# The second attention's row maxima by masked 32-row products four at a time, and one more transform level as additions in the ternary feed-forward

**Profiler page.** One profiled execution on the slowest core, in us unless ns is written; L12 is line 12 of the kernel. 1 busy time (PEld: TensorE's weight loads), 2 busy tenths in 40 slices (PEclk: granted clock), 3 DMA queues, 4 the chain that ended last, 5 costly groups with the idle time before them and its releaser, 6 DMA issues. The chain is left out here.

```text
span 2342.4 us, 35447 instructions
## 1 busy us (share of the span) xinstructions
PE 2002.7 (85%) x12000; PEld 776.3 (33%) x12000; DVE 1519.6 (65%) x2412; ACT 1272.8 (54%) x1901; POOL 1344.5 (57%) x887
## 2 busy tenths in 40 slices
PE   3999999999999966999884898998996539999970
PEld 1222222222222222444441222232321535666640
DVE  5555555555555557676556777877873876777758
ACT  2576666687777554554421665666665424545520
POOL 2687878887888754666704222232321657888850
PEclk8999999999999988999995999999998559999985
DMA  3122222122222047000003133322330236777738
GB/s 104 33 66 74 68 69 65 43 69 74 64 69 60 20 120 204 1 1 1 1 1 78 38 61 63 65 49 57 61 60 13 74 95 192 218 231 219 231 129 344
DMA packets 164968, 204.19 MB, mean 87 GB/s; under 512 B 40892, under 2 KB 112956, under 8 KB 162632
## 3 DMA queue, kind: packets, MB, share of 16 engines
q1 hardware_dynamic: 143832, 163.27, 25.0%
q0 software_dynamic: 15360, 33.60, 4.6%
q10 hardware_dynamic: 5616, 5.32, 0.7%
HBM read 158.75 MB, written 59.85 MB: 93 GB/s over the span
## 5 line engine op out<-in xcount | busy, mean ns | idle before, releaser
L700 DVE TENSOR_REDUCE a_negmax<-a_ps_max 128x2 f32<-128x1024 f32 x256 | 312.1, 1219 | 213.4 <-PE a_ps_max L477 213.4
L1158 DVE TENSOR_REDUCE a_negmax<-a_ps_max 128x1 f32<-128x512 f32 x512 | 328.3, 680 | 104.6 <-PE a_ps_max L999 104.0
L1105 ACT ACTIVATE a_probs<-a_ps_st 128x512 f32<-128x512 f32 x512 | 276.4, 597 | 166.5 <-PE a_ps_st L1026 166.3
L618 ACT ACTIVATE a_probs<-a_ps_st 128x1024 f32<-128x1024 f32 x256 | 262.4, 1025 | 163.9 <-PE a_ps_st L497 163.9
L430 POOL TENSOR_TENSOR a_added_up<-a_added_up,a_probs 128x1024 f32<-128x1024 f32 x128 | 301.7, 2357 | 10.1 <-ACT a_probs L618 7.8
L508 PE MATMUL a_ps_o<-a_probs,a_values 128*64 128x512 f32 x1024 | 276.2, 618 | 0.0
L430 POOL TENSOR_TENSOR a_added_up<-a_probs 128x1024 f32<-128x1024 f32 x64 | 150.5, 2352 | 152.6 <-ACT a_probs L618 152.5
L999 PE MATMUL a_ps_max<-a_k_st,a_q_st 96*128 96x512 f16 x512 | 204.2, 400 | 32.2 <-issue 27.2
L1026 PE MATMUL a_ps_st<-a_q_st,a_k_st 97*128 97x512 f16 x512 | 198.1, 391 | 1.4 <-ACT a_probs L1105 1.3
L43 PE MATMUL s_gu<-s_xT,m_gu_h 128*128 128x384 f16 x768 | 188.5, 328 | 1.9 <-DVE s_xT L2352 1.9
L954 POOL TENSOR_TENSOR a_heads_out<-a_plain,a_inverse 128x512 f32<-128x512 f32 x32 | 40.8, 1275 | 252.3 <-DMA a_inverse<-a_dram_inverse 252.3
(11 more groups left out here) (451 smaller groups left out, 4378.7 us busy)
## 6 DMA issues: line engine op xcount, KB each, us to landing
m_raw<-in_guT SPq DMA_DIRECT2D x32, 768.0 KB, 4.8
m_y_tok<-f_nothing SPq DMA_DIRECT2D x16, 1024.0 KB, 10.1
c_yg<-m_y_tok SPq DMA_DIRECT2D x16, 1024.0 KB, 8.0
a_inverse<-a_dram_inverse SPq DMA_DIRECT2D x124, 128.0 KB, 3.0
a_ctx_in<-in_ctx SPq DMA_DIRECT2D x32, 256.0 KB, 3.2
a_w_raw<-in_wgT SPq DMA_DIRECT2D x32, 256.0 KB, 3.0
a_w_raw<-in_wuT SPq DMA_DIRECT2D x32, 256.0 KB, 3.1
a_w_raw<-in_wdT SPq DMA_DIRECT2D x32, 256.0 KB, 2.8
```

Of the source, the lines that this page charges most:

```text
L618: act.activation(probs[:, s % RING, :, :], ps_st[:, :, :], ACT.Exp).then_inc(exped, 1)
L700: dve.tensor_reduce(negmax[:, v % 2, :, i % KD], ps_max[:, :, :], AX.X, ALU.max, negate=True).then_inc(maxed, 1)
L1105: act.activation(probs[:, s // HG % 3, s % HG, :], ps_st[:, s % BANKS, :], ACT.Exp, scale=DH1 ** -0.5).then_inc(exped, 1)
L1158: dve.tensor_reduce(negmax[:, g % 2, at:at + 1], ps_max[:, i % BANKS, :], AX.X, ALU.max, negate=True).then_inc(maxed, 1)
```

**Old kernel.**

| what | value |
|---|---|
| time, median of 3 runs | 2341.09 us (2338.83 to 2343.42) |
| profiled execution: time, span | 2344.23 us, 2342.4 us |
| granted TensorE clock, mean over the span | 0.932 |
| TensorE matmuls busy | 2002.7 us (85%) |
| VectorE busy | 1519.6 us (65%) |
| ScalarE busy | 1272.8 us (54%) |
| GpSimd busy | 1344.5 us (57%) |

**Computes.**

```python
def _L0_ffn_ref(x, w_gate, w_up, w_down):          # H = 512, I = 2048
    gate = bitlinear(x, w_gate)                    # act_quant(x) @ weight_quant(w).T
    up = bitlinear(x, w_up)
    intermediate = silu(gate) * up
    return h_bitlinear(intermediate, w_down)       # act_quant(fwht(intermediate)) @ weight_quant(w_down).T
...
def _L1_xattn_ref(x, c, Wq, bq, Wk, bk, Wv, bv, Wo, bo):   # 8 heads of 16 channels, 512 x 512 scores
    q, k = _apply_rotary(q_emb, q), _apply_rotary(k_emb, k)
    scores = einsum('bhtc,bhsc->bhts', q, k) / sqrt(16)
    p_attn = softmax(scores, axis=-1)
    out = einsum('bhts,bhsc->bhtc', p_attn, v)
    return _proj(out, Wo, bo)
...
x = x + _L0_xattn_ref(_layernorm(x), ctx_2048, ...)
x = x + _L0_ffn_ref(_layernorm(x), ...)
x = x + _L1_xattn_ref(_layernorm(x), ctx_2048, ...)
x = x + _L1_ffn_ref(_layernorm(x), ...)
```

**Patch.** In the second attention the maxima products take the rotated queries and keys as they lie, in high halves only and without the copies stacked through DRAM: each takes 32 rows, two heads' channels, with one head's queries set to zero by two extra ScalarE activations with a mask, and four such products on four row groups fill four PSUM banks. VectorE reduces two banks with one instruction. The maxima products are issued four at a time, once in four steps, ten such sets ahead; the maxima of all eight heads are transposed and placed once per batch instead of twice. The score products have two PSUM banks instead of three. The values have three buffers instead of two, and projections, transposes and the output product move to other steps.

In the feed-forward a third transform level is done by additions over two blocks of four chunks: the sum on VectorE, the difference on VectorE too, but for the first two pairs of blocks on GpSimd. TensorE's products then have 256 sign columns instead of 512, in the same number. VectorE does the first two levels for blocks 0 to 4 and 15, the peak is read from two banks at a time, the token tiles begin at slot 23 instead of 19, and the float16 halves have three buffers of eight chunks instead of two of sixteen.

```diff
-    AHEAD = 26
+    QUADS = STEPS // 4
+    AHEAD = QUADS + 2
     HG = 4
     MR = 96
     M = 2 * DH1
     NAMES = ["wq1T", "wq1pT", "wk1T", "wk1pT", "wv1T"]
     GROUPS = 2 * B
-    AT_VALUES, AT_OUT = 3, 29
-    AT_TRANSPOSE, AT_ROWS = 2, 4
-    BANKS = 3
-    AT_TILES = {12: 0, 15: 1, 18: 2, 21: 3}
+    AT_MAX = 1
+    AT_TILES = {4: 0, 8: 1, 12: 2, 16: 3, 20: 4}
+    AT_TRANSPOSE, AT_OUT = 25, 30
+    BANKS = 2
...
-        qk_h, qk_l = sb("qk_h", [P, 2, D], F16), sb("qk_l", [P, 2, D], F16)
+        qk_h, qk_l = sb("qk_h", [P, 2, 2, D], F16), sb("qk_l", [P, 2, D], F16)
+        q_own = sb("q_own", [P, 2, 2, D], F16)
         q_st, k_st = sb("q_st", [P, RING, H, D], F16), sb("k_st", [P, RING, H, D], F16)
-        values = sb("values", [P, 2, KD, H, M], F32)
+        values = sb("values", [P, 3, KD, H, M], F32)
...
-        negmax = sb("negmax", [P, 2, KD * HG], F32)
-        max_rows = sb("max_rows", [KD * HG, 2, P], F16)
+        negmax = sb("negmax", [P, 2, H, KD], F32)
+        max_rows = sb("max_rows", [KD * H, 2, P], F16)
...
-        ps_max, ps_st = ps("ps_max", [P, BANKS, D]), ps("ps_st", [P, BANKS, D])
+        ps_max, ps_st = ps("ps_max", [P, HG, D]), ps("ps_st", [P, BANKS, D])
         ps_o, ps_misc = ps("ps_o", [P, D]), ps("ps_misc", [P, D])
-        ps_rows = ps_misc[0:KD * HG, 0:P]
+        ps_rows = ps_misc[0:KD * H, 0:P]
...
-            def max_product(i):
-                n, g, t, hh = i // STEPS, i // 16, i % 16 // HG, i % HG
-                if i % STEPS == 0:
+            def max_products(i):
+                n, e, t = i // QUADS, i % QUADS // KD, i % KD
+                if i % QUADS == 0:
+                    pe.wait_ge(evac_high, 2 * n + 2)
+                need(pe, maxed, 2 * i)
+                for pair in range(HG):
+                    rows = slice(M * pair, M * pair + M)
+                    last = nc.tensor.matmul(ps_max[:, pair, :], q_own[rows, n % 2, e, P * t:P * t + P], qk_h[rows, n % 2, 1, :], start=True, stop=True)
+                    if pair % 2 == 1:
+                        last.then_inc(max_scores, 1)
+
+            def transpose_maxima(n):
+                pe.wait_ge(maxed, 2 * QUADS * (n + 1))
+                need(pe, maxrow, n)
+                pe.wait_ge(v_sum, min(B, n + 2))
+                nc.tensor.transpose(ps_rows, negmax[:, n % 2, :, :].rearrange("p h t -> p (h t)"), ident32[:, :]).then_inc(tposed, 1)
+
+            def score_product(s):
+                n, g, j, hh = s // STEPS, s // 16, s % 16 // HG, s % HG
+                if s % STEPS == 0:
                     for m in range(2):
                         pe.wait_ge(stacked[m], 48 * (n + 1))
-                need(pe, maxed, i - BANKS + 1)
-                h = HG * (g % 2) + hh
-                nc.tensor.matmul(ps_max[:, i % BANKS, :], q_st[0:MR, n % RING, h, P * t:P * t + P], k_st[0:MR, n % RING, h, :],
-                                 start=True, stop=True).then_inc(max_scores, 1)
-
-            def transpose_maxima(g):
-                n = (g - 1) // 2
-                pe.wait_ge(maxed, 16 * g + 16)
-                need(pe, maxrow, g)
-                if g % 2 == 1:
-                    need(pe, v_sum, min(B, n + 2))
-                    need(pe, residual, n - 1)
-                elif g > 0:
-                    need(pe, rot_step, 4 * min(B, n + 3))
-                nc.tensor.transpose(ps_rows, negmax[:, g % 2, :], ident32[:, :]).then_inc(tposed, 1)
-
-            def max_step(i):
-                max_product(i)
-                if i % 16 == AT_TRANSPOSE and i > 16:
-                    transpose_maxima(i // 16 - 1)
-
-            def score_product(s):
-                n, g, j, hh = s // STEPS, s // 16, s % 16 // HG, s % HG
-                if s % 16 == 0:
-                    pe.wait_ge(rows_in, 16 * (g + 1))
+                    pe.wait_ge(rows_in, 16 * (n + 1))
                 if s == 2 * STEPS:
                     pe.wait_ge(ones_set, 1)
                 need(pe, exped, s - BANKS + 1)
...
             for s in range(STEPS * B):
                 n, r = s // STEPS, s % STEPS
                 score_product(s)
-                if s + AHEAD < STEPS * B:
-                    max_step(s + AHEAD)
-                elif s + AHEAD == STEPS * B + AT_TRANSPOSE:
-                    transpose_maxima(GROUPS - 1)
+                if s % 4 == AT_MAX and s // 4 + AHEAD < QUADS * B:
...
-                need(act, spilled[m], 32 * n)
-                act.activation(qk_h[:, m, :], rot_a[:, m, :], ACT.Copy).then_inc(evac_high, 1)
-
-            def place_maxima(g):
-                n, heads = g // 2, slice(HG * (g % 2), HG * (g % 2) + HG)
-                act.wait_ge(maxrow, g + 1)
-                act.dma_start(q_st[MR:MR + 1, n % RING, heads, :], max_rows[:, g % 2, :]).then_inc(rows_in, 16)
+                need(act, spilled[m], 32 * (n - 1))
+                need(act, max_scores, 2 * QUADS * (n - 1))
+                if m == 0:
+                    for e in range(2):
+                        act.activation(q_own[:, n % 2, e, :], rot_a[:, 0, :], ACT.Copy, scale=vecs[:, 5 + e:6 + e])
+                act.activation(qk_h[:, n % 2, m, :], rot_a[:, m, :], ACT.Copy).then_inc(evac_high, 1)
+
+            def place_maxima(n):
+                act.wait_ge(maxrow, n + 1)
+                need(act, scores, STEPS * (n - RING + 1))
+                if n == 2:
+                    act.wait_ge(ring_set, 1)
+                act.dma_start(q_st[MR:MR + 1, n % RING, :, :], max_rows[:, n % 2, :]).then_inc(rows_in, 16)
...
-            def maxima(i):
-                g = i // 16
-                dve.wait_ge(max_scores, i + 1)
-                if i % 16 == 0:
-                    need(dve, tposed, g - 1)
-                at = KD * (i % HG) + i % 16 // HG
-                dve.tensor_reduce(negmax[:, g % 2, at:at + 1], ps_max[:, i % BANKS, :], AX.X, ALU.max, negate=True).then_inc(maxed, 1)
-
-            def keep_rows(g):
-                dve.wait_ge(tposed, g + 1)
-                need(dve, rows_in, 16 * (g - 1))
-                dve.tensor_scalar(max_rows[:, g % 2, :], ps_rows, 1 / WS, None, ALU.mult).then_inc(maxrow, 1)
-
-            def max_step(i):
-                if i % 16 == AT_ROWS and i > 16:
-                    keep_rows(i // 16 - 1)
-                maxima(i)
+            def maxima(i, part):
+                n, e, t = i // QUADS, i % QUADS // KD, i % KD
+                dve.wait_ge(max_scores, 2 * i + part + 1)
+                if i % QUADS == 0 and part == 0:
+                    need(dve, tposed, n - 1)
+                first = HG * part + e
+                dve.tensor_reduce(negmax[:, n % 2, first:first + 3:2, t], ps_max[:, 2 * part:2 * part + 2, :], AX.X, ALU.max, negate=True).then_inc(maxed, 1)
+
+            def keep_rows(n):
+                dve.wait_ge(tposed, n + 1)
+                need(dve, rows_in, 16 * (n - 1))
+                dve.tensor_scalar(max_rows[:, n % 2, :], ps_rows, 1 / WS, None, ALU.mult).then_inc(maxrow, 1)
...
-    LAG = 19
+    LAG = 23
     PREPARED_AT = (2, 6, 10, 14)
     HALF = FF // 2
-    VECTOR_BLOCKS = (0, 2, 3)
+    VECTOR_QUADS = (0, 1, 2, 3, 4, CH // NB - 1)
+    POOL_DIFFERENCES = (0, 1)
+    PAIRS = CH // (2 * NB)
...
-        h, h2, hb = (sb(n, [P, NB, G * P], F32) for n in ("h", "h2", "hb"))
-        hh, hl = sb("hh", [P, 2, NC_, G * P], F16), sb("hl", [P, 2, NC_, G * P], F16)
-        peak = sb("peak", [P, 2, NB], F32)
+        h, h2 = (sb(n, [P, NB, G * P], F32) for n in ("h", "h2"))
+        h3, hb = (sb(n, [P, 2, NB, G * P], F32) for n in ("h3", "hb"))
+        hh, hl = sb("hh", [P, 3, 2 * NB, G * P], F16), sb("hl", [P, 3, 2 * NB, G * P], F16)
+        peak = sb("peak", [P, 2, 2], F32)
...
-        HIGH_AT = {NB * A + (6 if A in VECTOR_BLOCKS else 7 if A == 1 else 5): A for A in range(CH // NB)}
+        SUM_AT = {{0: 10, 1: 18, PAIRS - 1: CH + 1}.get(p, 8 * p + 11): p for p in range(PAIRS)}
...
             elif step == 2:
                 eng.wait_ge(paired, 2 * A + 2)
-                need(eng, low_done, A)
-                eng.tensor_tensor(hb[:, 0:2, :], h2[:, 0:2, :], h2[:, 2:4, :], ALU.add).then_inc(butterflied, 1)
+                need(eng, summed, A // 2)
+                need(eng, differed, A // 2)
+                eng.tensor_tensor(h3[:, A % 2, 0:2, :], h2[:, 0:2, :], h2[:, 2:4, :], ALU.add).then_inc(crossed, 1)
             else:
-                eng.tensor_tensor(hb[:, 2:4, :], h2[:, 0:2, :], h2[:, 2:4, :], ALU.subtract).then_inc(butterflied, 1)
+                eng.tensor_tensor(h3[:, A % 2, 2:4, :], h2[:, 0:2, :], h2[:, 2:4, :], ALU.subtract).then_inc(crossed, 1)
+
+        def last_level(eng, p, part, op, done):
+
+            eng.wait_ge(crossed, 4 * p + 4)
+            need(eng, low_done, 2 * (p - 1) + part + 1)
+            eng.tensor_tensor(hb[:, part, :, :], h3[:, 0, :, :], h3[:, 1, :, :], op).then_inc(done, 1)
+
+        def chunks_of(p, part):
+            return p % 3, slice(NB * part, NB * part + NB)
...
-            for A in range(CH // NB):
```

(128 more changed lines are left out.)

117 lines of the change are left out of this document (58 added, 59 removed).

**After the run.** The edit cost 2.7% of the run time.

The changed kernel takes 2403.07 us (median of 3 runs, 2401.74 to 2405.18) against 2341.09 us: 1.027 times the time before, 95% interval 1.024 to 1.029. It is slower by 62 us, where 2276 us were forecast.

What follows compares the result with a forecast made beforehand. TensorE was taken to pace the feed-forward's overlap, with no engine full in the second attention. Minus 30 us in the feed-forward and minus 35 us in the attention took 2341.09 to 2276 us, range 2220 to 2325.

Steps and rivals of the forecast that it cites:

- The transform products cost half, 3.5 us less per token tile.: Feed-forward overlap, TensorE: half the columns of a tile's 32 transform products go, about 0.11 us each, 3.5 us per tile.
- VectorE gains two additions, 2.4 us per tile: Feed-forward: two 2048-element additions per pair of blocks, at 1.22 us per 1024 elements; 0.3 us saved by joined peaks.
- 17 us per tile over 41 slots, minus 37: Feed-forward overlap: TensorE and VectorE both need about 15 us per tile and wait on each other; 174 against 211 us.
- Four more leading slots cost about 16 us: Feed-forward, before the overlap: four added leading slots lengthen it by about 16 us.
- The tail gains about 9: Feed-forward, after the overlap: the tail gets about 9 us shorter.
- Four 32-row products overlap.: Second attention, TensorE: four maxima products, about 0.85 us at full rate, should overlap on four row groups.
- 3.85 us per four steps, minus 35: Second attention: four steps fall from 4.12 to 3.85 us, 128 times, despite two score banks and a TensorE burst.
- The strongest way to the other side: 32-row products do not overlap, ScalarE starves, plus 49 us; VectorE eats the feed-forward's gain: about 2380 us; slower had 0.11.

**Why the prediction was wrong.**

The forecast was 2276 us and a gain; the kernel took 2403 us. The main cause of the loss is two waits on VectorE that the forecast did not have. In the feed-forward (from 376.5 to 406.1 us) VectorE's two-operand additions and GpSimd's instructions shut each other out (the exclusion, in what follows); with instructions of the same size that read one operand, so that the transform is not computed, the feed-forward fell to 371.4 us. In the second attention one add to the residual stood in VectorE's order between the two halves of a set of row maxima; with the add moved behind the second half, the steady part, from the first exponential to the last, fell from 525.2 to 484.3 us, below the 508.5 us of the kernel before. A third part, 15.4 us, is a longer run-up to the first exponential, read from the traces and not tried by an experiment.

Point by point:

- **The transform products cost half, 3.5 us less per token tile.** Right. At full clock (2.4 GHz) the usual distance from one to the next fell from 216 to 109 ns, 3.4 us over the 32 of a tile. (The forecast's working, half of 50 us over 257 matmuls, gives 0.10 us each and not 0.11.)
- **"VectorE gains two additions, 2.4 us per tile", at the pace of another instruction's 1.22 us per 1024 elements.** This step failed. The bare length was right, 2282 ns for the shortest addition of 2048 elements. In the changed kernel the mean was 3529 ns, the longest 5.6 us, and GpSimd's first-level additions went from 2354 ns to about 3350. The price was taken from an instruction with its one tensor operand in PSUM, which took 1211 to 1225 ns all 32 times in the changed kernel too. The trace of the kernel before had the sign: of VectorE's 12 additions of 1024 elements, eleven took 1.2 us and one took 5.08 us, beside an instruction of GpSimd from 906.31 to 910.84.

```profile
905.69 1.23 DVE L1317 TENSOR_TENSOR f_h<-f_h 128x1024 f32<-128x1024 f32 x1
...
906.31 4.52 POOL L1342 TENSOR_TENSOR f_hl<-f_hb,f_hh 128x2048 f16<-128x2048 f32 x1 [2.02 <-ACT f_hh L1466]
...
906.83 5.08 DVE L1319 TENSOR_TENSOR f_h<-f_h 128x1024 f32<-128x1024 f32 x1
```

  The Trainium skill, page "SBUF — State Buffer", section "Who interferes with whom", states that a VectorE instruction with two SBUF inputs contends with a GpSimd instruction that reads SBUF. The same page of the Trainium skill, section "Summary: rules for kernel authors", adds that the one issued second blocks until the first is done. The trace agrees: in the changed kernel two 1.2 us additions that began behind instructions of GpSimd took 4.68 and 5.07 us, each until 1.08 us after that instruction's end.
- **"17 us per tile over 41 slots, minus 37".** This step failed too. Measured were 21.0 us per tile (214.8 us over 41 slots), minus 2, from 19.3 us per tile before (216.8 us over 45 slots, where the forecast had 211). The exclusion is 11.1 us of the missing 35. Without it a tile still took 19.9 us, and 18.4 us with VectorE's additions of the last level cut to 64 elements. So much of the bare length of VectorE's new work comes on top of TensorE's and does not hide beside it: of 22.8 us in the overlap, up to 15.6. The additions, two in a row, hold back the gate scaling, which TensorE waits for before its next gate and up products: 2.8 us in all in the overlap before, 36.0 in the changed kernel, 26.6 without the exclusion, 10.2 with the additions cut. What kept the last case above 17 us stays open.
- **"Four more leading slots cost about 16 us".** They cost 31.2. Without the exclusion it was 7.4 (69.4 against 62.0), so 23.8 us of the loss are exclusion: in these slots VectorE does all additions of the first two levels while GpSimd splits the blocks.
- **"The tail gains about 9".** It gained nothing, 79.2 against 78.5 us. The slots got cheaper, 3.4 against 4.1 us, but there are 23 instead of 19.
- **Four 32-row products overlap.** Right: a set of four is busy for about 0.41 us, 0.10 us each against 0.39 for the old ones. The Trainium skill, page "TensorEngine Tiling (Array Packing)", section "Tiling Modes", says that tiles of the array work independently of each other; the trace agrees.
- **"3.85 us per four steps, minus 35".** This step failed by a wait that it left out, and its base was too high. The base of 4.12 us came from a window of 200 us; over the whole steady part of the kernel before four steps took 3.97 us (508.5 us over 128), so 3.85 would have been worth 16 us and not 35. The changed kernel took 4.10 us. The forecast summed each engine's load and named the third score bank as a cost. The missing wait is at the turn between batches: VectorE stood for the output product with half a set of maxima unread, and TensorE's next set, with the value products and the scores behind it, waited for all four banks. In the kernel before the same add never waited for its product at these turns. With the add behind the second half, VectorE's stand fell from 1.81 to 0.68 us and the distance between two sets from 6.13 to 4.66 us, at full clock and at 13 turns: 19 of the 40.9 us gained. The other 22 are an estimate for 61.8 us less at half clock (1.2 GHz), at the 0.35 us per microsecond by which the changed kernel's batches with and without half clock differ. A batch without half clock then took 30.8 us, which is the forecast's 3.85 us per four steps. The bank alone, taken from the kernel before, cost 11.2 us; given back in the changed kernel with the maxima products in pairs, it left the steady part at 521.3 us.
- **The run-up was left out.** The forecast counted steps between the first and the last exponential only. The sets of maxima take 3.06 us there, not 2.4, and all heads must be done rather than half: 25.7 us of maxima ahead of the first scores against 12.0.

The strongest way to the other side, about 2380 us, was right in one half: VectorE did eat the feed-forward's gain. Its other half, products that do not overlap and starve ScalarE, did not happen, and the time came out above even that case. Its sum was off as well: 49 us more in the attention and no gain in the feed-forward are 2390 us.

Between the medians of the changed kernel and of the two runs without them, the exclusion and the order account for about 33 and 40 us; by the ratios to the kernel before, measured beside each run, for about 29 and 37 us. If the two add up, an estimate with both mended is 2330 to 2337 us, 4 to 11 us under the kernel before. That was not run; neither was a way to keep the real additions free of the exclusion.

**What to carry to other kernels.**

Before moving work to VectorE, look at what GpSimd does at that time and at how many operands in SBUF the new instruction reads; compare the shortest and longest duration of the same instruction in the trace (here 1.2 and 5.1 us), since a wait for the other engine was counted as busy time here and showed as no wait. When banks are handed over in sets, go through the consumer's order and ask which instruction with a wait of its own stands between two reads of one set: here such a place was worth 40.9 us, and exchanging two lines was enough to find it. Look at more than one turn, and at the clock in each: the first one read here was one of the three at half clock. And price the run-up of a pipeline by itself when its unit grows: what is produced in half batches is waited for half as long.

**What the runs showed of the hardware.**

- A 1024-element float32 addition of VectorE from SBUF took 1.22 us with GpSimd idle and 4.68 or 5.07 us beside GpSimd's instructions of 4.08 and 5.04 us. A reduction over an axis of length one that copies as many elements took 1.21 us in every one of 24 cases, and left GpSimd at 2354 ns.
- The normalisation of the attention's rows, one operand in SBUF and a result there, took 0.54 us in 15 of 16 cases in the kernel before. In the changed kernel it took 1.16 us in 13 of 16, each of them begun 0.28 us behind an instruction of GpSimd of the same 1.16 us; what this cost was not tried.
- TensorE's mean granted clock from 1350 to 1790 us, in the steady attention, was 0.93 with the longer stalls at the turn of the batch and 1.00 with the shorter ones, while TensorE's busy time was almost the same (358.0 and 363.5 of 440 us). The value products of one group took 1.94 us in the lowered stretch and 1.06 us at full clock.
